# The issue order of all five engines of a six-layer linear-attention kernel is replaced by another one

## The edit

No instruction is added, taken away or resized, save one extra wait in `last_hidden_chunk`. The calls stand in another order on TensorE, ScalarE, VectorE and GpSimd. On SyncE only the loads of w2 for layers 1 to 5 move ahead of two transposes; its repeating part is cut at another point but issues in the same order. The repeating part on the other engines:

```diff
@@ TensorE @@
             def slot(s):
-                attention(s - 2)
-                output(s - 4, 4)
-                output(s - 4, 5)
-                output(s - 4, 6)
-                output(s - 4, 7)
-                if group_of(s) is not None:
-                    apply_expert(group_of(s))
-                hidden(s - 3, 0)
-                hidden(s - 3, 1)
-                keys(s - 1)
-                queries(s - 1)
-                hidden(s - 3, 2)
-                hidden(s - 3, 3)
-                keys_by_token(s - 1)
-                output(s - 3, 0)
-                output(s - 3, 1)
-                key_sums(s - 1)
-                output(s - 3, 2)
-                context(s - 1)
-                hidden(s - 3, 4)
-                hidden(s - 3, 5)
-                mixing(s - 1)
-                output(s - 3, 3)
-                queries_by_feature(s - 1)
-                hidden(s - 3, 6)
-                hidden(s - 3, 7)
# (each call below stands under "if s > 10" or a like condition)
+                context(s - 3)
+                hidden(s - 5, 5)
+                output(s - 5, 3)
+                queries_by_feature(s - 3)
+                mixing(s - 3)
+                hidden(s - 5, 6)
+                hidden(s - 5, 7)
+                attention(s - 3)
+                apply_expert(group_of(s - 1))
+                output(s - 5, 4)
+                output(s - 5, 5)
+                hidden(s - 4, 0)
+                output(s - 5, 6)
+                hidden(s - 4, 1)
+                output(s - 5, 7)
+                keys(s - 2)
+                hidden(s - 4, 2)
+                queries(s - 2)
+                output(s - 4, 0)
+                keys_by_token(s - 2)
+                hidden(s - 4, 3)
+                output(s - 4, 1)
+                key_sums(s - 2)
+                hidden(s - 4, 4)
+                output(s - 4, 2)
@@ VectorE, from the middle of its slot @@
-                add_y(s - 4, 1)
                 if group_of(s) is not None:
                     expert_bias(group_of(s))
+                statistics2(s - 2)
+                leaky(s - 4, 7)
+                statistics1(s, 0)
+                leaky(s - 3, 0)
+                add_y(s - 4, 1)
+                leaky(s - 3, 1)
                 statistics1(s, 1)
-                leaky(s - 3, 0)
                 key_maxima(s - 1)
-                leaky(s - 3, 1)
+                blocks_of_norm2(s - 2)
                 query_maxima(s - 1)
-                blocks_of_norm2(s - 2)
                 leaky(s - 3, 2)
+                leaky(s - 3, 3)
                 query_sums(s - 1)
                 scale_key_sums(s - 1)
                 sum_reciprocals(s - 1)
...
```

The written-out start and end on TensorE, in three pieces:

```diff
             warm_up()
+            first_items_by_feature(0)
             value_bias(0)
-            first_items_by_feature(0)
             output_bias(0)
-            normalised_tiles(0, 0)
             keys(0)
             queries(0)
+            normalised_tiles(0, 0)
...
             hidden(3, 1)
-            mixing(4)
-            output(2, 6)
-            output(2, 7)
+            attention(4)
             hidden(3, 2)
+            hidden(3, 3)
+            keys(5)
             value_bias(5)
-            attention(4)
-            hidden(3, 3)
+            queries(5)
...
             def last_hidden_chunk():
                 n = ITEMS - 1
+                pe.wait_ge(sig("xn2_lo_ready"), 2 * ITEMS)
                 pe.wait_ge(sig("attn_done"), ITEMS)
...
-            output(22, 6)
             output(22, 7)
+            last_hidden_chunk()
             hidden(23, 2)
+            output(23, 0)
             hidden(23, 3)
-            output(23, 0)
             output(23, 1)
...
             last_output_chunks(0)
-            last_hidden_chunk()
             last_output_chunks(1)
```

More of the change, by code:

```diff
@@ L399, in _ @@
                     .then_inc(sig("ffn_loaded"), 16)
+            feature_major2(1)
+            feature_major2(2)
             feature_major1(4)
@@ L410, in _ @@
             feature_major1(9)
-            def slot(s):
-                groups(s)
-                feature_major2(s - 2)
-                feature_major1(s)
+            groups(10)
+            feature_major2(8)
+            feature_major1(10)
+            groups(11)
+            feature_major2(9)
+            def slot(s):
+                if s < 23:
+                    feature_major1(s + 1)
+                if s < 23 and s + 1 < 23:
+                    groups(s + 2)
+                if s < 23 and s + 1 < 23:
+                    feature_major2(s)
             for s in range(10, 24):
@@ L661, in _ @@
             warm_up()
+            first_items_by_feature(0)
             value_bias(0)
-            first_items_by_feature(0)
             output_bias(0)
-            normalised_tiles(0, 0)
             keys(0)
             queries(0)
+            normalised_tiles(0, 0)
+            keys_by_token(0)
+            normalised_tiles(0, 1)
             first_items_by_feature(1)
-            normalised_tiles(0, 1)
-            keys_by_token(0)
+            key_sums(0)
             logits(0)
-            key_sums(0)
+            context(0)
@@ L673, in _ @@
             keys(1)
+            mixing(0)
             normalised_tiles(1, 0)
-            context(0)
+            queries_by_feature(0)
             queries(1)
-            mixing(0)
-            queries_by_feature(0)
             normalised_tiles(1, 1)
+            attention(0)
             value_bias(1)
+            logits(1)
+            first_items_by_feature(2)
+            output_bias(1)
             keys_by_token(1)
-            attention(0)
-            logits(1)
-            output_bias(1)
@@ L696, in _ @@
+            logits(2)
             keys_by_token(2)
-            logits(2)
-            norm2_by_feature(0)
-            output_bias(2)
             first_items_by_feature(3)
+            normalised_tiles(3, 0)
             key_sums(2)
-            normalised_tiles(3, 0)
+            hidden(0, 0)
             context(2)
-            hidden(0, 0)
+            hidden(0, 1)
             normalised_tiles(3, 1)
             mixing(2)
-            hidden(0, 1)
+            hidden(0, 2)
             logits(3)
+            hidden(0, 3)
@@ L709, in _ @@
             queries_by_feature(2)
+            output(0, 0)
+            hidden(0, 4)
+            attention(2)
             value_bias(3)
-            hidden(0, 2)
-            output(0, 0)
-            hidden(0, 3)
+            output(0, 1)
             ranks()
-            attention(2)
-            hidden(0, 4)
             hidden(0, 5)
-            keys(3)
[L719 to L724, removed]
+            output(0, 2)
@@ L725, in _ @@
+            hidden(0, 6)
+            output_bias(3)
+            output(0, 3)
+            hidden(0, 7)
+            keys(3)
             output(0, 4)
+            queries(3)
             output(0, 5)
+            hidden(1, 0)
             output(0, 6)
+            hidden(1, 1)
             output(0, 7)
-            queries(3)
+            hidden(1, 2)
             keys_by_token(3)
-            hidden(1, 0)
-            hidden(1, 1)
+            output(1, 0)
+            hidden(1, 3)
             key_sums(3)
-            hidden(1, 2)
@@ L735, in _ @@
-            hidden(1, 3)
-            output(1, 0)
             output(1, 1)
@@ L767, in _ @@
             hidden(2, 6)
+            output(2, 4)
             hidden(2, 7)
             key_sums(4)
-            output(2, 4)
             output(2, 5)
             context(4)
+            output(2, 6)
+            output(2, 7)
+            mixing(4)
             queries_by_feature(4)
@@ L775, in _ @@
             hidden(3, 1)
-            mixing(4)
-            output(2, 6)
-            output(2, 7)
+            attention(4)
             hidden(3, 2)
+            hidden(3, 3)
+            keys(5)
             value_bias(5)
-            attention(4)
-            hidden(3, 3)
+            queries(5)
             output_bias(5)
+            hidden(3, 4)
             output(3, 0)
-            hidden(3, 4)
-            keys(5)
-            queries(5)
             output(3, 1)
+            output(3, 2)
             keys_by_token(5)
-            output(3, 2)
             output(3, 3)
+            key_sums(5)
             hidden(3, 5)
-            key_sums(5)
-            hidden(3, 6)
             context(5)
             queries_by_feature(5)
+            hidden(3, 6)
             mixing(5)
@@ L800, in _ @@
             queries(6)
-            keys(6)
             output(3, 4)
             output(3, 5)
+            keys(6)
             output(3, 6)
             output(3, 7)
-            keys_by_token(6)
             hidden(4, 0)
             hidden(4, 1)
+            keys_by_token(6)
+            hidden(4, 2)
+            output(4, 0)
             key_sums(6)
-            hidden(4, 2)
+            output(4, 1)
             hidden(4, 3)
+            hidden(4, 4)
+            output(4, 2)
+            hidden(4, 5)
+            output(4, 3)
             context(6)
```

(187 more changed lines are left out.)

542 lines of the change are left out of this document (270 added, 272 removed).

## The computation

```python
def attn(x, ...):                       # DEPTH = 6, HEADS = 8, FF = 4 * 128
    for i in range(DEPTH):
        xn = layernorm(x, ln1_w[i], ln1_b[i])
        q, k, v = heads(xn @ wq[i]), heads(xn @ wk[i]), heads(xn @ wv[i])
        q = softmax(q, axis=-1)
        k = softmax(k, axis=-2)
        context = einsum('bhnd,bhne->bhde', k, v)
        x = merge(einsum('bhnd,bhde->bhne', q, context)) @ wo[i] + bo[i] + x
        xn = layernorm(x, ln2_w[i], ln2_b[i])
        hdn = xn @ w1[i]
        x = where(hdn >= 0, hdn, 0.01 * hdn) @ w2[i] + x
    return x

xn = layernorm(x)                       # x: (4, 1024, 128) float32
s = attn(xn, ...)
g = silu(top1_expert(xn))               # softmax router, one 128x128 expert per token
out = x + s * g
```

## Where the time went without the edit

| | before |
|---|---|
| median of 3 runs | 590.46 us (589.13 to 591.93) |
| span of the profiled execution | 588.1 us (the execution itself lies within the three times above) |
| PE busy | 574.6 us, 98% |
| PE weight loads busy | 512.2 us, 87% |
| DVE busy | 488.7 us, 83% |
| ACT busy | 434.7 us, 74% |
| POOL busy | 326.8 us, 56% |
| chain that ended last | PE 75%, POOL 8%, issue 5%, DVE 4%, DMA 3%, ACT 3% |

### One profiled run, no edit

The page is one execution under the profiler, slowest core; times in us unless marked ns, Lnnn a source line. Parts: engine busy times, 40 slices in busy tenths (PEclk is TensorE's granted clock), DMA queues, the critical chain, the costliest instruction groups (busy, mean ns, idle before and its releaser), DMA issues.

```text
span 588.1 us, 12233 instructions
## 1 busy us (share of the span) xinstructions
PE 574.6 (98%) x4157; PEld 512.2 (87%) x4157; DVE 488.7 (83%) x831; ACT 434.7 (74%) x764; POOL 326.8 (56%) x396
## 2 busy tenths in 40 slices
PE   7999999999999999999999999999999999999997
PEld 7899888888978989889889898898898898888887
DVE  4887898979878888889889888888898788788675
ACT  2679595875876877868868768768778687687762
POOL 6897145656853863441451542433524767877663
PEclk9999999999999999999999999999999999999999
DMA  8409242323323344445444435445452442432202
GB/s 268 120 12 327 75 161 82 128 91 124 130 86 118 104 130 144 120 132 164 124 136 156 128 127 164 110 154 151 113 164 68 120 148 83 126 130 62 79 37 108
DMA packets 75374, 73.57 MB, mean 125 GB/s; under 512 B 27312, under 2 KB 65584, under 8 KB 75312
## 3 DMA queue, kind: packets, MB, share of 16 engines
q1 hardware_dynamic: 72688, 68.51, 37.1%
q0 software_dynamic: 2048, 4.20, 2.4%
q10 hardware_dynamic: 576, 0.09, 0.1%
HBM read 40.26 MB, written 32.51 MB: 124 GB/s over the span
## 4 chain that ended last, share of the span: by engine, by line
PE 75%; POOL 8%; issue 5%; DVE 4%; DMA 3%; ACT 3%; SPq 1%; another core or an unknown queue 0%; ACTq 0%; DVEq 0%; POOLq 0%
PE psY L538 24%; PE psH L432 6%; PE psT L580 6%; PE psH L433 6%; PE psH L434 6%; PE psS L612 6%; PE psM L592 6%; PE psT L427 5%; PE psT L646 5%; PE psS L481 2%; POOL gate L2130 1%; POOL qsm L2176 1%; DMA turned<-through 1%; POOL gate L2111 1%; POOL rstd L2079 1%
## 5 line engine op out<-in xcount | busy, mean ns | idle before, releaser
L538 PE MATMUL psY<-w_all,hid 128*128 128x128 f32 x1504 | 183.4, 275 | 1.5 <-DVE hid L1599 0.8
L538 PEld LDWEIGHTS psY<-w_all,hid 128*128 128x128 f32 x1504 | 177.0, 192 | 4.9 <-issue 2.3
L1599 DVE TENSOR_TENSOR hid<-psH,hsl 128x512 f32<-128x512 f32 x191 | 126.9, 678 | 17.5 <-ACT hsl L990 16.3
L990 ACT ACTIVATE hsl<-psH 128x512 f32<-128x512 f32 x191 | 108.1, 591 | 36.4 <-PE psH L434 32.7
L2176 POOL TENSOR_TENSOR qsm<-qe,qrec 128x1024 f32<-128x1024 f32 x24 | 46.5, 1938 | 107.9 <-DVE qrec L1675 107.9
L2154 POOL TENSOR_TENSOR xn_lo<-xn,xn_hi 128x512 fp32r<-128x512 f32 x48 | 60.7, 1285 | 66.7 <-ACT xn_hi L1062 65.2
L432 PE MATMUL psH<-xn_hi,w_hi 128*128 128x512 f32 x191 | 85.7, 449 | 1.0 <-DVE hid L1599 1.0
L1028 ACT ACTIVATE xh<-X,shift,rstd 128x128 f32<-128x128 f32 x188 | 77.0, 483 | 7.5 <-POOL shift L2083 7.2
L433 PE MATMUL psH<-xn_hi,w_lo 128*128 128x512 f32 x191 | 75.6, 396 | 0.0
L434 PE MATMUL psH<-xn_lo,w_hi 128*128 128x512 f32 x191 | 75.3, 394 | 0.0
L2079 POOL TENSOR_TENSOR rstd<-veps,minus_half 128x8 f32<-128x8 f32 x44 | 73.3, 1666 | 0.0
(11 more groups left out here) (163 smaller groups left out, 997.5 us busy)
## 6 DMA issues: line engine op xcount, KB each, us to landing
through<-turn SPq DMA_DIRECT2D x22, 512.0 KB
turn<-through SPq DMA_DIRECT2D x88, 128.0 KB
through<-blocks SPq DMA_DIRECT2D x20, 512.0 KB
turned<-through SPq DMA_DIRECT2D x80, 128.0 KB
wb<-expert_rows SPq DMA_DIRECT2D x40, 128.0 KB, 2.0
sorted_x<-blocks SPq DMA_DIRECT2D x5, 512.0 KB, 5.5
xs_xsT<-sorted_x SPq DMA_DIRECT2D x40, 64.0 KB, 2.4
sorted_y<-ys SPq DMA_DIRECT2D x10, 256.0 KB, 2.4
```

The lines of the kernel that those rows point to most:

```text
L538: last = nc.tensor.matmul(tile(psY, t), tile(hid[:, c, :], t), w2_all[:, n // NBATCH, c, :], start=(c == 0 and t == 0), stop=(c == NC - 1) ...
L990: nc.scalar.activation(hsl[:, i % 2, :], psH[:, i % 2, :], ACT.Copy, scale=SLOPE) \
L1599: nc.vector.tensor_tensor(hid[:, i % NC, :], psH[:, i % 2, :], hsl[:, i % 2, :], ALU.max) \
```

## A guess before measuring

The prediction took TensorE to bound the kernel. It subtracted 7.5 us (6 us from between the items, 1.5 us from the start and the last hidden chunk) from 590.5 us, giving 583 us, between 575 and 591.

## Timing with the edit

The edit cost 0.64% of the run time.

| | before | after |
|---|---|---|
| median | 590.46 us (588.06 to 591.93, 5 runs) | 594.19 us (593.90 to 594.73, 5 runs) |
| ratio to before | | 1.0064 (95% interval 1.004 to 1.0087) |
| span of the profiled execution | 588.1 us | 592.8 us |
| PE busy | 574.6 us | 574.5 us |
| DVE, ACT, POOL busy | 488.7, 434.7, 326.8 us | 491.1, 436.3, 327.1 us |

The new order makes the kernel slower by 3.7 us. TensorE is busy as long as before and stands 4.7 us longer. The medians differ by less than the spans because executions of the kernel before come with different granted TensorE clocks: of the 56 timed beside the experiments, 28 show a mean clock of 0.999 or 1.000 and took 588.4 to 591.3 us (median 589.6), the others show 0.994 to 0.997 and took 589.6 to 593.7 us (median 591.6). The kernel after shows 0.999 or 1.000 in all five, so at the full clock the loss is nearer 4.6 us.

What follows compares the result with a forecast made beforehand.

Steps and rivals of the forecast that it cites:

- the repeated slots are full: Repeated slots: TensorE is busy throughout from 250 to 300 us, so no order wins there; the slot stays about 22.95 us.
- the start may give something: First 30 us, TensorE idle 3.8 us: 1.5 us to come from here and the last hidden chunk together.
- the end gives its share: Last 18 us, TensorE idle 3.4 us: the last hidden chunk moves ahead of the tail, sharing 1.5 us with the start.
- about half of the 11.9 us lost between items: Written-out items: of 11.9 us lost where items follow each other more slowly than in full slots, 6 us come back.
- a computed need of 22.06 us an item: Key projections 22.95 us apart with one expert group of 0.89 us between them: an item alone costs 22.06 us.
- I see no chain there that becomes longer: Repeated slot: no chain outgrows the work put in front of it, so the slot stays at about 22.95 us.
- The other side: Repeated slots: `attention` follows `mixing` too soon, TensorE stands 0.4 us in each of 14, 594 us; slower by over 0.5%: 0.12.

## Looking back

### Why the prediction was wrong

The forecast was 583 us, with 575 to 591; the kernel took 594.19 us, 0.64% more than the 590.46 before.

The main cause of the measured outcome is the new order of the written-out items between 60 and 200 us: TensorE stands 8.7 us there instead of 3.4, and the chain of waits that ends last runs along GpSimd's list instead of TensorE's. With this stage put back into the old order on the four compute engines the kernel took 592.0 us, a ratio of 1.0026 to the kernel before instead of 1.0064. With GpSimd's new order alone put back into that kernel it took 599.95 us, 8 us more, with waits of 2.32, 1.92 and 2.51 us for exactly the results that now stand behind more scatters; 5.9 us of the longer span are standing time, 2.5 us a longer busy time, with the granted clock at 0.50 behind one of the waits. A scatter holds GpSimd for 1.26 us, and the new list has 4 to 8 more of them ahead of work that TensorE needs soon.

Point by point:

- That the repeated slots are full and no order wins anything there was right for those with an expert group: 22.91 us an item, against 22.95. In the last slots, without a group, the new order loses 1.6 us over two items, from the keys of item 20 to those of item 22 (47.5 us, against 45.9).
- That the start may give something was right: TensorE stands 1.4 us less in the first 60 us. That the end gives its share was not: with the old order up to 222 us and the new one behind it the kernel took 592.4 us beside 590.4 of the kernel before, with waits of 0.66, 0.66 and 1.28 us near 480, 505 and 545 us, and 0.6 us at the joint of the two orders.
- The step that failed is the largest term: "about half of the 11.9 us lost between items" was to come back, 6 us. The 11.9 us are distances between key projections less a computed need of 22.06 us an item, in two stretches (7.2 us in items 4 to 10, 4.7 us in items 10 to 23). They were taken for time that an order can win, but TensorE stands for 2.8 us of the one and 1.0 us of the other in the kernel before (length of the stretch, then PE busy):

```profile
97.05:237.55 140.50, 137.71 (x977) 120.84 (x977) 118.68 (x200) 107.11 (x192) 89.11 (x101) 1.00 0.34 111
237.55:537.08 299.53, 298.55 (x2169) 267.09 (x2169) 255.36 (x410) 234.16 (x419) 148.17 (x176) 1.00 0.44 131
```

In the other 8.1 us TensorE is busy, and its busy time did not change with the order: 574.6 and 574.5 us. Part of it is that 22.06 us is too little for an item: the two items that start at 466.5 and 489.5 us have no expert group, and TensorE is busy for 22.7 us in each. Nor was it read from anything that this order wins even the 3.8 us; between 60 and 200 us TensorE's standing time grew from 3.4 to 8.7 us.

- The sentence "I see no chain there that becomes longer" looked at TensorE's list in the repeated slot alone. The lists of the other engines in the written-out part were in the diff too: on GpSimd, the scaling of item 5's queries moves behind two more pairs of scatters there. The trace of before had the length of a scatter, 1.26 us from start to start.
- The other side was named with a wrong mechanism. `attention` behind `mixing` was to cost 0.4 us in each of 14 slots; the wait for the mix shows up as 0.2 to 0.3 us, twice in the whole span. The time that it gave, 594 us, is the measured one by chance, and does not follow from its own terms either: 14 times 0.4 is 5.6 us, which added to 583 gives 588.6 and added to 590.5 gives 596.1.

How much of the stage's loss in the full change is GpSimd's alone stays open. In the full change only two of the waits name GpSimd, 0.79 and 1.78 us for scaled queries. The others name VectorE and ScalarE; that they too go back to GpSimd's queue is read from the chain of waits, and no run shows it. The opposite trial, GpSimd's old list under the new lists of the others, was not made. In those orders the engines would wait for each other in a ring: the old list has two scatters ahead of the deviations of item 5, the scatters need the row indices, VectorE's new list has these behind a `leaky` whose `slope` ScalarE's new list has behind the norm of item 5, and that needs the deviations. With the row indices written early this ring is gone, and that pair was not tried.

Moving single calls did not settle it either. With the query scalings moved ahead of scatters the kernel took 594.4 us, with the row indices written earlier 594.3 us; TensorE stood 8.4 and 8.6 us between 60 and 200 us, where it had stood 8.7. With moves at every one of the five long waits it took 595.6 us. TensorE stood 7.9 us there, the largest wait being 2.56 us for a low part that the moved scatters now held up, and was busy 2.0 us longer, with the clock at 0.50 behind that wait.

### What to carry to other kernels

Where engines have fixed lists, read the diff of each list, and above all of the engine that is busy half of the time but holds long calls that nobody waits for: what moves in front of a call that the bottleneck needs is paid once the slack ahead of that call is used up, however much idle time that engine has on average. Here four scatters more, 5.0 us of GpSimd's time, cost TensorE 2.3 us. Time that an order could win is at most the time for which the bottleneck stands, and it is an upper bound and no forecast; before half of it is booked, take the two or three calls that feed the bottleneck and count what now stands in front of them. And a wait that is removed in a tightly coupled stage is won only if the next input of the same item is ready too.

### What the runs showed of the hardware

A small operation of VectorE can last as long as the GpSimd operation that runs beside it. The same 128x8 integer operation of `pad_counts` took 0.16 us in the kernel before, where GpSimd was idle, and 1.85 us in the kernel after, where GpSimd scaled queries. VectorE's timeline of the kernel before, then VectorE's and GpSimd's of the kernel after:

```profile
72.05 0.16 DVE L1460 TENSOR_SCALAR pad_int<-count_neg 128x8 int32<-128x8 int32 x1
```

```profile
83.95 1.85 DVE L1549 TENSOR_SCALAR pad_int<-count_neg 128x8 int32<-128x8 int32 x1
```

```profile
83.84 1.94 POOL L2271 TENSOR_TENSOR qsm<-qe,qrec 128x1024 f32<-128x1024 f32 x1 [2.50 <-DVE qrec L1764]
```

Both end at about 85.8 us. The operation of `experts_of_tiles` on 128x320 elements took 0.47 us in the kernel before and 2.71 us in the one after, again across a query scaling. The operation of `pad_counts` stood ahead of `mask_context(3)`, for which TensorE waited 0.97 us. These long operations do not explain the loss: with both moved away from the query scalings they took 0.16 and 0.48 us, VectorE's busy time fell from 491.1 to 487.7 us, and the kernel (the one with moves at all five waits) took 595.6 us. The Trainium skill, page "GPSIMD Engine Reference", section "Specifications", states that GpSimd's interfaces to SBUF are shared with VectorE, with contention when the VectorE instruction runs in a 2-port performance mode or has two SBUF inputs. The operation of `experts_of_tiles` has two SBUF inputs, and the trace agrees, with 2.71 against 0.47 us. That of `pad_counts` has one, and whether it ran in such a mode no run here shows.

The second surprise is how far one late call reaches: with the row indices written about 9 us later in the kernel before, and nothing else changed, the kernel took 600.8 us, 10 us more. In the traced execution, of 597.7 us, GpSimd's, ScalarE's and TensorE's queues stand in turn, for 8.6, 8.2 and 7.4 us.

A wait of TensorE can cost more than its length. Behind waits of 1.92 and 2.56 us in two of the kernels (the one with GpSimd's new order alone in the stage, and the one with moves at all five waits) the granted clock stood at 0.50 for about 3 us, and TensorE's busy time over the whole span was 2.5 and 2.0 us longer than in the kernel that each was made from. Behind waits of 2.32 and 2.51 us in the first of them it stayed at 1.00, so the length of the wait alone does not decide it.
